# A graph layer with a residual norm: straight-line code, one home for x, y and the output, the mask on ScalarE, the normalisation on GpSimd

### What does this kernel compute?

```python
h = x @ W_loop.T
g = h @ Wg_loop.T
vals = (h + b_loop) * sigmoid(g + bg_loop)
s = einsum('bnm,bmd->bnd', (swapaxes(adj, -1, -2) == 1), vals)
y = x + relu(s)
out = (y - mean(y)) / sqrt(var(y) + 1e-5)      # over the 128 features
```

### What does the change do?

The loops are gone: all 16 groups are written out. One tile `rows` of 16 groups holds x, then y in its place, then the output in the same place; `adj` has a home for every group too, so no load waits for a buffer, and eight groups are asked for ahead. One ScalarE instruction makes the mask, relu(1024*adj - 1023), and its row sum is the test. GpSimd no longer makes the mask; it normalises three of four graphs and keeps the power. VectorE now scales the variance and makes the shift. The weights' high parts are copied by ScalarE. Group 0 is projected first and its bias product added last, and x of group 1 is transposed behind that. In the tail ScalarE normalises the group before the last, and VectorE the last.

```diff
-RING = 4
-ROUNDS = GROUPS // RING
-WARM_UP = 12
-WARM_STEP = 3
-ACT_NORM = 3
-ACT_NORM_END = (4, 4, 1, 0)
-DVE_MOMENTS = 2
-STORE_LAG = 7
+LAST = GROUPS - 1
+AHEAD = 8
+MASKS = 4
+VALS = 3
+WARM_UP = 16
+STEEP = 1024.0
+NORM_POOL = {LAST - 1: (), LAST: ()}
+NORM_ACT = {LAST - 1: (0, 1, 2, 3), LAST: ()}
+NORM_DVE = {LAST: (0, 1, 2, 3)}
...
+        rows = sb("rows", [128, GROUPS, GB, D], F32)
+        adj_sb = sb("adj_sb", [128, GROUPS, GB, N], I32)
+        mask = sb("mask", [128, MASKS, GB, N], F32)
+        xT_hi = sb("xT_hi", [128, 2, GB * N], F32R)
+        xT_lo = sb("xT_lo", [128, 2, GB * N], F32R)
         gate = sb("gate", [128, 2, GB, D], F32)
-        vals = sb("vals", [128, RING, GB, D], F32)
-        y = sb("y", [128, RING, GB, D], F32)
-        o_sb = sb("o_sb", [128, RING, GB, D], F32)
-        stats = sb("stats", [128, RING, GB, 3], F32)
-        var_eps = sb("var_eps", [128, RING, GB], F32)
-        neg_mean = sb("neg_mean", [128, RING, GB], F32)
-        rstd = sb("rstd", [128, RING, GB], F32)
-        shift = sb("shift", [128, RING, GB], F32)
-
-
-        excess = sb("excess", [128, RING, GB, N], BF16)
-        row_excess = sb("row_excess", [128, GROUPS], F32)
+        vals = sb("vals", [128, VALS, GB, D], F32)
...
+            sp.dma_start(w_nat[:, 0, :], w_loop).then_inc(w_in, 16)
+            def load_x(g):
+                sp.dma_start(rows[:, g, :, :], x_g[g]).then_inc(x_in[g], 16)
+            def load_adj(g):
+                sp.dma_start(adj_sb[:, g, :, :], adj_g[g]).then_inc(adj_in[g], 16)
+            def store(g, graphs):
+                sp.dma_start(out_g[g, :, span(graphs), :], rows[:, g, span(graphs), :]).then_inc(stored, 16)
+            load_x(0)
+            for g in range(1, AHEAD):
+                load_x(g)
+                load_adj(g - 1)
+            for g in range(LAST):
+                if norm_pool(g):
+                    sp.wait_ge(o_pool, through(norm_pool, g))
+                if norm_act(g):
+                    sp.wait_ge(o_act, through(norm_act, g))
+                if norm_dve(g):
+                    sp.wait_ge(o_dve, through(norm_dve, g))
+                store(g, range(GB))
+                if g + AHEAD <= GROUPS:
+                    load_adj(g + AHEAD - 1)
+                if g + AHEAD < GROUPS:
+                    load_x(g + AHEAD)
+            sp.wait_ge(o_dve, through(norm_dve, LAST) + 1)
+            store(LAST, parts(LAST)[1])
...
+            def make_rstd(g):
+                for i, graphs in enumerate(parts(g)):
+                    pool.wait_ge(var_ready, upto(g, i))
+                    pool.tensor_tensor(rstd[:, g, span(graphs)], var_eps[:, g, span(graphs)],
                                        minus_half[:, span(graphs)], ALU.pow).then_inc(rstd_ready, 1)
-                if act_norm(group) > 0:
-                    pool.wait_ge(rstd_ready, count)
-                    pool.tensor_tensor(shift[:, k, :], neg_mean[:, k, :], rstd[:, k, :], ALU.mult)\
-                        .then_inc(shift_ready[k], 1)
-
-            def slot(rnd, k):
-                here = at(rnd, k, 0)
-                if here is not None:
-
-                    wait(pool, sums_done, at(rnd, k, RING))
-                    wait_apart(pool, adj_in[k], 16 * (rnd + 1))
-
-                    pool.tensor_scalar(mask[:, k, :, :], adj_sb[:, k, :, :], 1.0, 0.0, ALU.mult, ALU.add)\
-                        .then_inc(mask_ready[k], 1)
-                back = at(rnd, k, 3)
-                if back is not None:
-                    make_rstd(back)
-
-            run_slots(pool, slot, 3)
+            def normalise(g):
+                if norm_pool(g):
+                    pool.wait_ge(shift_ready, g + 1)
+                    for b in norm_pool(g):
+                        ts = pool.tensor_scalar(rows[:, g, b, :], rows[:, g, b, :], rstd[:, g, b:b + 1],
+                                                shift[:, g, b:b + 1], ALU.mult, ALU.add)
+                    ts.then_inc(o_pool, 1)
+            for g in range(GROUPS):
+                if g >= 1:
+                    normalise(g - 1)
+                make_rstd(g)
...
+            pe.wait_ge(wg_in, 16)
+            pe.transpose(sum_ps[1][:, 0, :], wg_nat[:, 0, :], ident[:, :]).then_inc(wgT_done, 1)
+            pe.wait_ge(w_in, 16)
+            pe.transpose(sum_ps[0][:, 0, :], w_nat[:, 0, :], ident[:, :]).then_inc(wT_done, 1)
+            pe.wait_ge(wgT_copied, 1)
+            pe.matmul(hg_ps[1][:, 0, 0, :], w_nat[:, 0, :], wgT[:, 0, :], start=True, stop=True)\
                 .then_inc(wprod_done, 1)
+            transpose_x(0)
+            pe.wait_ge(wlo_ready, 2)
+            pe.wait_ge(hi_ready, 1)
+            project_hi(0, range(GB), clear=True)
+            pe.wait_ge(lo_ready, 1)
+            project_lo(0, range(GB))
+            pe.wait_ge(bias_step, 2)
+            add_bias(0, start=False).then_inc(hg_done, 1)
+            transpose_x(1)
+            for s in range(2, GROUPS + 2):
+                p = s - 1
+                if p < GROUPS:
+                    if p >= 2:
+                        pe.wait_ge(vals_ready, upto(p - 2))
+                    add_bias(p, start=True)
+                    pe.wait_ge(hi_ready, p + 1)
+                    project_hi(p, range(0, 2))
+                    pe.wait_ge(lo_ready, p + 1)
+                    mm = project_lo(p, range(0, 2))
+                    if p == LAST:
+                        mm.then_inc(hg_done, 1)
+                if s < GROUPS:
+                    transpose_x(s)
+                if p < LAST:
+                    project(p, range(2, 3))
+                aggregate(s - 2)
+                if p < LAST:
+                    project(p, range(3, 4)).then_inc(hg_done, 1)
+                if p == LAST:
+                    project(p, range(2, 4)).then_inc(hg_done, 1)
...
+            act.dma_start(wg_nat[:, 0, :], wg_loop).then_inc(wg_in, 16)
...
+            act.wait_ge(wT_done, 1)
+            act.activation(wcat_hi[:, 0, :], sum_ps[0][:, 0, :], ACT.Copy).then_inc(whi_ready, 1)
+            act.wait_ge(wprod_done, 1)
+            act.activation(wcat_hi[:, 1, :], hg_ps[1][:, 0, 0, :], ACT.Copy).then_inc(whi_ready, 1)
...
+            def make_mask(g):
+                act.wait_ge(adj_in[g], 16)
+                if g >= MASKS:
+                    act.wait_ge(sums_done, upto(g - MASKS))
+                act.activation(mask[:, g % MASKS, :, :], adj_sb[:, g, :, :].bitcast(U32), ACT.Relu,
+                               bias=1.0 - STEEP, scale=STEEP,
+                               accum_out=row_steep[:, g:g + 1]).then_inc(mask_ready, 1)
+            def normalise(g):
+                if norm_act(g):
+                    act.wait_ge(shift_ready, g + 1)
+                    for b in norm_act(g):
+                        a = act.activation(rows[:, g, b, :], rows[:, g, b, :], ACT.Identity,
+                                           bias=shift[:, g, b:b + 1], scale=rstd[:, g, b:b + 1])
+                    a.then_inc(o_act, 1)
+            for s in range(GROUPS + 4):
+                if s < GROUPS:
+                    copy_hi(s)
+                if s >= 4:
+                    normalise(s - 4)
+                if 1 <= s <= GROUPS:
+                    make_gate(s - 1)
+                if s < GROUPS:
+                    make_mask(s)
+            act.wait_ge(o_dve, through(norm_dve, LAST))
+            act.dma_start(out_g[LAST, :, 0:GB // 2, :], rows[:, LAST, 0:GB // 2, :]).then_inc(stored, 16)
...
+            def scale_var(g, i):
+                graphs = span(parts(g)[i])
+                dve.wait_ge(stats_ready, upto(g, i))
+                dve.tensor_scalar(var_eps[:, g, graphs], stats[:, g, graphs, 2], 1.0 / D, EPS, ALU.mult, ALU.add)\
+                    .then_inc(var_ready, 1)
+            def make_shift(g):
+                if norm_pool(g) or norm_act(g):
+                    dve.wait_ge(rstd_ready, upto(g))
+                    dve.scalar_tensor_tensor(out=shift[:, g, :], in0=stats[:, g, :, 1], scalar=-1.0,
+                                             in1=rstd[:, g, :], op0=ALU.mult, op1=ALU.mult)\
+                        .then_inc(shift_ready, 1)
+            def normalise(g, i):
+                graphs = [b for b in norm_dve(g) if b in parts(g)[i]]
+                if graphs:
+                    dve.wait_ge(rstd_ready, upto(g, i))
+                    for b in graphs:
+                        ts = dve.tensor_scalar(rows[:, g, b, :], rows[:, g, b, :], stats[:, g, b, 1:2],
+                                               rstd[:, g, b:b + 1], ALU.subtract, ALU.mult)
+                    ts.then_inc(o_dve, 1)
+            for s in range(GROUPS):
+                copy_lo(s)
+                if s >= 2:
+                    make_y(s - 2, 0)
+                if s >= 3:
+                    make_shift(s - 3)
+                if s >= 1:
+                    make_vals(s - 1, 0)
+                if s >= 2:
+                    measure(s - 2, 0)
+                    scale_var(s - 2, 0)
```

(218 more changed lines are left out.)

212 lines of the change are left out of this document (33 added, 179 removed).

### What does the profiler show before the change?

How to read it: one execution, slowest core, us unless ns; L and a number is a source line. 1 busy time by engine, 2 the same in 40 slices (tenths; PEclk the granted TensorE clock), 3 DMA queues, 4 the chain that set the end, 5 groups by cost and what they waited for, 6 DMA issues and landing times.

```text
span 67.5 us, 1626 instructions
## 1 busy us (share of the span) xinstructions
PE 56.5 (84%) x433; PEld 53.4 (79%) x433; DVE 49.8 (74%) x113; ACT 47.6 (71%) x112; POOL 36.7 (54%) x86
## 2 busy tenths in 40 slices
PE   0976599999999999999999999999999999920020
PEld 0954599999999999999899999999999999810000
DVE  0007325688778898989798989898989898998920
ACT  0623077473789898989898989898998989976000
POOL 5000573307675848585949393759494853649400
PEclk9999999999999999999999999999999999999655
DMA  0779998009182639698879798969688905073780
GB/s 0 200 212 308 294 288 237 15 22 288 57 264 84 199 107 260 196 276 222 243 197 273 230 268 221 292 190 298 204 246 239 273 8 157 13 203 96 218 246 0
DMA packets 25941, 12.90 MB, mean 191 GB/s; under 512 B 848, under 2 KB 25936, under 8 KB 25936
## 3 DMA queue, kind: packets, MB, share of 16 engines
q1 hardware_dynamic: 24848, 12.32, 64.7%
q10 hardware_dynamic: 1088, 0.52, 2.8%
HBM read 8.65 MB, written 4.19 MB: 190 GB/s over the span
## 4 chain that ended last, share of the span: by engine, by line
PE 72%; DVE 10%; DMA 9%; issue 3%; SPq 1%; ACT 1%; DVEq 0%; ACTq 0%
PE hg_ps L444 21%; PE sum_ps L463 18%; PE xT_ps L422 11%; PE hg_ps L449 11%; PE hg_ps L437 10%; DMA x_sb<-in_x 9%; DVE o_sb L686 3%; DVE stats L674 3%; DVE y L665 2%; ACT gate L572 1%; DVE vals L655 1%; SPq L290 1%; SPq L289 1%; PE xT_ps L513 1%; DVE var_eps L272 0%
## 5 line engine op out<-in xcount | busy, mean ns | idle before, releaser
L582 ACT ACTIVATE o_sb<-y,shift,rstd 128x128 f32<-128x128 f32 x45 | 20.0, 483 | 0.9 <-POOL shift L379 0.9
L444 PE MATMUL hg_ps<-wcat_hi,xT_hi 128*128 128x256 f32 x64 | 19.6, 318 | 0.0
L374 POOL TENSOR_TENSOR rstd<-var_eps,minus_half 128x4 f32<-128x4 f32 (+1 forms) x17 | 16.6, 979 | 2.0 <-DVE neg_mean L276 0.8
L444 PE MATMUL hg_ps<-wcat_lo,xT_hi 128*128 128x256 f32 x64 | 17.3, 281 | 0.0
L463 PE MATMUL sum_ps<-vals,mask 128*128 128x128 f32 x124 | 16.5, 275 | 0.1
L463 PEld LDWEIGHTS sum_ps<-vals,mask 128*128 128x128 f32 x124 | 15.2, 191 | 0.3 <-issue 0.3
L449 PE MATMUL hg_ps<-wcat_hi,xT_lo 128*128 128x256 f32 x64 | 15.2, 281 | 0.0
L655 DVE TENSOR_TENSOR vals<-hg_ps,gate 128x512 f32<-128x512 f32 (+1 forms) x17 | 11.1, 659 | 4.5 <-ACT gate L572 4.5
L572 ACT ACTIVATE gate<-hg_ps 128x512 f32<-128x512 f32 (+1 forms) x17 | 9.7, 574 | 6.2 <-PE hg_ps L449 6.2
L646 DVE TENSOR_TENSOR xT_lo<-xT_ps,xT_hi 128x512 fp32r<-128x512 f32 x16 | 11.0, 690 | 3.8 <-ACT xT_hi L564 3.7
L444 PEld LDWEIGHTS hg_ps<-wcat_lo,xT_hi 128*128 128x128 f32 x64 | 12.2, 190 | 0.7
(11 more groups left out here) (38 smaller groups left out, 35.3 us busy)
## 6 DMA issues: line engine op xcount, KB each, us to landing
adj_sb<-in_adj SPq DMA_DIRECT2D x16, 256.0 KB, 3.7
x_sb<-in_x SPq DMA_DIRECT2D x15, 256.0 KB, 3.3
out<-o_sb SPq DMA_DIRECT2D x15, 256.0 KB, 3.1
x_sb<-in_x ACTq DMA_DIRECT2D x1, 256.0 KB, 3.6
out<-o_sb ACTq DMA_DIRECT2D x1, 128.0 KB, 2.2
out<-o_sb SPq DMA_DIRECT2D x1, 128.0 KB, 1.9
w_nat<-in_L_gnn_W_loop SPq DMA_DIRECT2D x1, 64.0 KB, 2.7
wg_nat<-in_L_gnn_Wg_loop SPq DMA_DIRECT2D x1, 64.0 KB, 3.5
```

The lines of the kernel that those rows point to most:

```text
L374: pool.tensor_tensor(rstd[:, k, span(graphs)], var_eps[:, k, span(graphs)], minus_half[:, span(graphs)], ALU.pow).then_inc(rstd_ready, 1)
L444: pe.matmul(hg_ps[k % 2][:, b, :, :], xT_hi[:, k, b * N:(b + 1) * N], w[:, :, :], start=False, stop=True, skip_group_check=True)
L582: a = act.activation(o_sb[:, k, b, :], y[:, k, b, :], ACT.Identity, bias=shift[:, k, b:b + 1], scale=rstd[:, k, b:b + 1])
```

### What were the times without the change?

| what | before |
|---|---|
| time, median of three runs | 70.96 us |
| span of the profiled execution | 67.5 us |
| that execution's share of TensorE busy | 84% (56.5 us) |
| VectorE, ScalarE, GpSimd busy | 49.8, 47.6, 36.7 us |
| share of the chain that ended last: TensorE, VectorE, DMA | 72%, 10%, 9% |
| mask on GpSimd, 128x512 (L389) | 626 ns, x16 |
| test of adj on ScalarE, 128x512 (L591) | 620 ns, x16 |
| normalisation of one graph on ScalarE (L582) | 483 ns, x45 |
| power on GpSimd, 128x4 (L374) | 979 ns, x17 |
| DMA, mean | 191 GB/s |

### Faster or slower?

New time over old: 1.0298, so slower.

| what | before | after |
|---|---|---|
| time, median | 70.23 us (4 runs, 69.23 to 71.48) | 71.59 us (4 runs, 71.43 to 73.35) |
| ratio after/before, 95% interval | | 1.0298 (1.0248 to 1.0347) |
| span of the profiled execution | 67.5 us | 69.7 us (its time 71.43 us) |
| TensorE, VectorE, ScalarE, GpSimd busy | 56.5, 49.8, 47.6, 36.7 us | 58.2, 48.6, 38.0, 37.1 us |
| instructions | 1626 | 1366 |

The change made the kernel about 3% slower. The ratio leaves out executions that were disturbed, one of 73.35 us after and those near 71 us before, so it is larger than the quotient of the medians.

A forecast was written before the change was run, and what follows sets the result against it. TensorE was taken to bound the middle and VectorE to set the end. Plus 1.3 us (tail), minus 0.26 (middle), minus 0.2 (start) gave 0.84 us later: 71.8 us, range 69.8 to 73.2.

The forecast's parts named there:

- The start: Before the steady slots: group 0 projects without the second x tile, group 1's projection is no earlier; 0.2 us gain.
- The middle: Steady slots: TensorE bounds them with unchanged work per group, so at most 0.26 us comes back, if the loop costs it.
- GpSimd and ScalarE had room: Steady slots: with mask on ScalarE and three of four normalisations on GpSimd, other engines stay below 3.24 us a group.
- The tail: Last groups: VectorE waits out GpSimd's 1.01 us power at the third-last group's shift; last store about 1.3 us later.
- The last store leaves just behind a 256 KB store: Kernel's end: the last store follows a 256 KB store that waits for four ScalarE normalisations, 483 ns each.
- The strongest way to the other side: Start and tail: group 0 runs before the second tile lands and VectorE's tail gap is filled; 1.5 us off, 69.4 us.

The follow-up runs named there:

- the kernel before with the order alone changed: Kernel before, only x of group 1 transposed behind the whole of group 0's projection: 72.47 us median, where before takes 70.31 us; no ratio.

### Why was the prediction right in its time and wrong in its sum?

The forecast was 71.8 us (69.8 to 73.2), slower; 71.59 us was measured. The time and the direction held, but the amount did not: 0.84 us was forecast as the loss, and the measured ratio of 1.0298 is about 2.1 us on the 69.2 to 69.5 us of the kernel before's quickest executions, while the sum had been added to a median of 70.96 us. That the two differences cancel in the time is luck. The larger chance (0.45) had been put on a change within 2%, and 0.33 on what was measured, slower by over 2%.

The main cause of the measured slowdown is two places in the order of instructions, one at each end. At the start, x of group 1 is transposed behind the whole of group 0's projection, so that its copy on ScalarE is no longer hidden: with that one line moved back the kernel took 70.48 us and not 71.59 us. In the tail, VectorE stands 1.13 us in front of a shift that needs GpSimd's power: with that one line moved the kernel took 71.05 us. With both lines moved and the first loads as before it took 69.78 us where the kernel before took 69.52 us, a ratio of 1.0044 (1.0002 to 1.0086). The first loads are a smaller third part, which shows only once the order is mended: TensorE then waits for x of group 1 until 7.40 us with the changed loads and until 7.01 us with the loads as before, and the steady part begins 0.39 us earlier with the latter. With the loads alone put back the kernel took 71.85 us, so nothing came off; with both lines moved and the loads as changed it took 70.04 us on another chip, a ratio of 1.0130 (1.0087 to 1.0172).

On the span of the profiled executions, which grew by 2.2 us, the terms are 0.90 us later for the start, 0.12 us earlier for the middle, 1.01 us later for the tail and 0.4 us later for the last stores. The start alone, forecast 0.2 us earlier, makes 1.1 of the 1.4 us by which the sum fell short. Point by point:

- *The middle: TensorE bounds it, and at most 0.26 us can come back.* Right. It was 0.12 us: from group 2's to group 15's bias product 42.26 us became 42.14 us. But most of the 0.26 us was not the loop's cost: without the loop one window of three slots still takes 9.68 us and the next 9.87 us. That GpSimd and ScalarE had room was right too.
- *The start: 0.2 us of gain, since the projection of group 1 reaches its second half near 10.9 us, as before.* This is the step that failed. The low parts of that projection, 10.82 us before, ran at 11.62 us, and the first steady slot began 0.90 us later (14.00 against 13.10 us, at group 2's bias product). The estimate saw that the second set of transposes now stands behind group 0, but it names no price for the copy on ScalarE that has to follow them. The set ended near 10.2 us, the copy took from 10.24 to 10.84 us, and TensorE had only one bias product (0.72 us from 9.96 us) to do beside it. Before, that copy ran from 9.03 us, beside group 0's projection.
- *The tail: about 1.3 us from the shift behind its own variance.* The mechanism was right: VectorE's wait for the power was 1.13 us, and the last normalisation came 1.01 us later, counted from group 15's bias product. The size was a little high. Taking the wait away brought back 0.77 us, not all; one reason is that GpSimd then makes three normalisations (1.30 us) ahead of the next power, and no run splits the rest.
- *The last store leaves just behind a 256 KB store.* Right as a picture, but it was given no term in the sum. It is 0.4 us: 3.9 us from the last normalisation to the end of the span, against 3.5 us, and 3.9 us as well in every variant of the kernel after. That the bunched stores cause it is argued from the DMA's windows; no variant changed them.
- *The strongest way to the other side, group 0 running before the second tile lands.* Group 0 did run at 7.65 us without waiting for the second tile. But an early start of one group is worth nothing if the next group's chain starts later by more.

GpSimd's new work could have slowed VectorE, and did not in the operations that read PSUM: VectorE's means are 692 ns for the low part of x and 660 ns for the values, against 690 and 659 ns before, while GpSimd spent 18.5 us on normalisations. The Trainium skill (GPSIMD Engine Reference, Key points) names contention on the SBUF interfaces that the two engines share for VectorE instructions in a 2-port mode or with two SBUF inputs. The trace agrees as far as it goes: the operations compared here read one operand from PSUM. Where VectorE's small scaling of the variance, which has only SBUF operands, fell beside a GpSimd normalisation, once in each of the three kernels with the shift moved, it took 0.29 to 0.31 us, against 0.17 us everywhere in the kernel after; no run tests why.

### What carries over to other kernels?

In a pipeline bound by one engine, count the fill and the drain by the round trip of each tile through the other engines, not by that engine's work: start the next tile's chain before the long work on this one, even if this one then starts 0.16 us later. An instruction that needs another engine's answer to the instruction just before it belongs behind whatever else is ready, above all in the last slots, where no later work can absorb the wait. And when ScalarE loses 9.6 us of work but TensorE is busy in every slot, nothing is won by it.

### What was not expected of the hardware?

TensorE's first products run at two speeds, from execution to execution. The sixteen warm-up transposes took 3.45 us in the profile with the whole change and 3.67 us in the one with the shift moved; behind them, transposes of one 128x128 tile took 0.27 us in the one and 0.42 us in the other, and the four of group 0's x took 0.66 and 1.06 us. In the kernel before with the order alone changed, products of 256 columns took 0.41 us until 11.5 us and 0.28 us from 14.0 us on. The column of the granted clock reads 1.00 in these stretches, the upper level of 2.4 GHz, so it does not show the difference; the durations do. The executions with the whole change and with the shift moved reached group 2's bias product at 14.00 and 14.57 us, though their first slots hold the same instructions. The Trainium skill (TensorE: Matmul & The Clock Gate, Part 1) says that the number of slow matmuls at the start differs between runs of the same kernel; the traces agree with that, and a comparison of two starts needs several executions.

The power of 128x4 elements on GpSimd takes 1.01 us, of 128x2 still 0.72 us, while a normalisation of 128x128 elements there takes 0.45 us. It is short in data and long in the chain.
